# Rotary halves read across partitions, adds on GpSimd, and a reordered attention loop

## The diff under test

- The two swapped projections go. The channels of queries and keys are ordered with all even ones in rows 0 to 63 and all odd ones in rows 64 to 127, so that the partner of a channel lies 64 rows away: VectorE reads the other half from PSUM in two instructions of 64 rows each. GpSimd makes the two adds that end the rotation.
- Weights times values of a group run one step later on TensorE, and the transposes of the normalised tokens two steps behind; the stages of all engines are put into another order.
- The rounding of the weights' high half goes from ScalarE to GpSimd, in seven pieces instead of five and from step 2 instead of 4. The splitting of the biases goes from VectorE to GpSimd.
- The maxima over all partitions, before an all-reduce of GpSimd, are joined by a DMA to DRAM, a DMA that spreads the row over all partitions, and a maximum on VectorE.
- The first scatters are issued from step 12 on, four in a step up to step 15 (before: from step 11, five in a step up to step 16).
- Twelve shared pairs instead of ten run ahead of the routed ones, and 20 instead of 22 behind them.
- The inputs of odd groups are loaded into the end of another buffer, in two halves; the first two small loads are issued by ScalarE's queue.

The core of the diff:

```diff
-SJA = 10
+SJA = 12
...
-WGROUPS = 5
-WFIRST = 4
+WGROUPS = 7
+WFIRST = 2
...
-        k_ps, ks_ps = pre_ps[:, 1, 0, :], pre_ps[:, 1, 1, :]
-        v_ps, pv_ps = q_ps, ks_ps
+        q_ps, v_ps = pre_ps[:, 0, 0, :], pre_ps[:, 0, 1, :]
+        k_ps, pv_ps = pre_ps[:, 1, 0, :], pre_ps[:, 1, 1, :]
         s_ps, t1_ps = xp_ps[:, 0, :], xp_ps[:, 1, :]
...
+            def split_biases(i):
+                rest, part, kept = (biasw[:, 4 * n:4 * n + 4, :] for n in range(3))
+                part16 = bias[:]
+                eng.wait_ge(s_folded, 1)
+                link_b(nc.gpsimd.tensor_tensor(rowb[:, 3, :], rowb[:, 3, :], rowb[:, 4, :], ALU.add))
+                link_b(nc.gpsimd.tensor_copy(rest, rowb[:, 0:4, :]))
+                for k in range(BPARTS):
+                    link_b(nc.gpsimd.tensor_copy(part16, rest))
+                    link_b(nc.gpsimd.tensor_copy(part, part16))
+                    link_b(nc.gpsimd.tensor_tensor(rest, rest, part, ALU.subtract))
+                    link_b(nc.gpsimd.tensor_scalar(part, part, ident[0:BPARTS, k:k + 1], None, ALU.mult))
+                    if k == 0:
+                        link_b(nc.gpsimd.tensor_copy(kept, part))
+                    else:
+                        link_b(nc.gpsimd.tensor_tensor(kept, kept, part, ALU.add))
+                nc.gpsimd.tensor_copy(bias[:], kept).then_inc(s_bias, 1)
...
+            def spread(n, c):
+                nc.gpsimd.dma_start(maxima[n], mx[:, c]).then_inc(s_mxout[n], 16)
+                eng.wait_ge(s_mxout[n], 16)
+                nc.gpsimd.dma_start(mxrows[n], maxima[n].rearrange("(o p) n -> o p n", o=1).to_broadcast([P, P, c.stop - c.start])
+                                    ).then_inc(s_mxall[n], 16)
...
+            def rope_q(g):
+                done(eng, s_s, g)
+                done(eng, s_parts, 4 * g + 2)
+                nc.gpsimd.tensor_tensor(q_t, rparts[:, 0], rparts[:, 1], ALU.add).then_inc(s_ropeq, 1)
+
+            def rope_k(g):
+                done(eng, s_parts, 4 * g + 4)
+                nc.gpsimd.tensor_tensor(k_t, rparts[:, 2], rparts[:, 3], ALU.add).then_inc(s_ropek, 1)
+
+            def w_high(i):
+                g = i - WFIRST
+                if g == 0:
+                    eng.wait_ge(s_scales, 1)
+                c = split_columns(g)
+                for n, scale in ((0, up[:, 0:1]), (1, up[:, 2:3])):
+                    last = nc.gpsimd.tensor_scalar(whi[:, n, c], w32[:, n, c], scale, None, ALU.mult)
+                last.then_inc(s_whi, 1)
...
-            first_step = PART_GROUPS[0] + 3
-            per_step = 5
-
-            def scatter_four(i):
+            first_step = PART_GROUPS[0] + 4
+            per_step = 4
+
+            def scatter_two(i):
                 if i == first_step:
                     start_scatter(0)
-                for n in range(4):
+                for n in range(2):
                     scatter((i - first_step) * per_step + n)
 
-            def scatter_one(i):
-                scatter((i - first_step) * per_step + 4)
-
-            pipeline([(rstd2, -1), (scatter_four, 0, at(first_step, NG)), (join_gate, 0, at(0)), (join_maxima, 0, at(3)), (rstd1, 2),
-                      (scatter_one, 0, at(first_step, NG))])
-            for n in range((NG + 1 - first_step) * per_step, PART_B[0] * TOP):
+            def scatter_more(i):
+                for n in range(2, per_step):
+                    scatter((i - first_step) * per_step + n)
+
+            pipeline([(rstd1, 1), (rope_q, 0), (rope_k, 0), (split_biases, 0, at(-1)), (spread_gate, 0, at(-1)), (scatter_two, 0, at(first_step, NG - 1)),
+                      (rstd2, -1), (w_high, 0, at(WFIRST, WFIRST + WGROUPS - 1)), (spread_maxima, 0, at(1)),
+                      (scatter_more, 0, at(first_step, NG - 1))])
+            for n in range((NG - first_step) * per_step, PART_B[0] * TOP):
                 scatter(n)
...
             def qk(g):
+                done(eng, s_lnt, g + 1)
+                done(eng, s_parts, 4 * g)
+                nc.tensor.matmul(q_ps[:, 0:GT], wmat[:, 0, :], ln_t, start=True, stop=True).then_inc(s_qk, 1)
+                nc.tensor.matmul(k_ps[:, 0:GT], wmat[:, 1, :], ln_t, start=True, stop=True).then_inc(s_qk, 1)
+
+            def v_mm(g):
+                eng.wait_ge(s_folded, 1)
+                done(eng, s_v, g)
                 if g == 0:
-                    eng.wait_ge(s_bias, 1)
-                done(eng, s_lnt, g + 1)
-                done(eng, s_v, g)
-                nc.tensor.matmul(q_ps[:, 0:GT], wmat[:, 0, :], ln_t, start=True, stop=True).then_inc(s_qk, 1)
-                done(eng, s_lg, g - 2)
-                nc.tensor.matmul(qs_ps[:, 0:GT], wmat[:, 1, :], ln_t, start=True, stop=True).then_inc(s_qk, 1)
-                nc.tensor.matmul(k_ps[:, 0:GT], wmat[:, 2, :], ln_t, start=True, stop=True).then_inc(s_qk, 1)
-                done(eng, s_h2, g)
...
-            def v_mm(g):
-                done(eng, s_rp, 4 * g + 1)
-                add_bias(v_ps, 1)
+                    add_bias_row(v_ps, 1)
+                else:
+                    add_bias(v_ps, 1)
...
             def pv(g):
-                done(eng, s_rp, 4 * (g + 1))
+                if g == 0:
+                    eng.wait_ge(s_bias, 1)
+                done(eng, s_h2, g)
+                done(eng, s_lg, min(g - 1, NG - 2))
...
-            pipeline([(qk, 0), (ranks_early, 0, at(RANK_STEP)), (v_mm, 0), (h_first, 2), (s_mm, 0), (h_rest, 2), (fold_once, 0, at(-2)), (t2, -1), (lg, -2), (t1, 1), (pv, 0)],
-                     last=NG - 1)
+            pipeline([(qk, 0), (ranks_early, 0, at(RANK_STEP)), (pv, -1), (v_mm, 0), (t2, -2), (h_first, 2), (s_mm, 0), (t1, 1), (lg, -2), (h_rest, 2),
+                      (fold_once, 0, at(-2))], last=NG - 1)
...
             eng.wait_ge(s_wlo, WGROUPS)
+            eng.wait_ge(s_parts, 4 * NG)
             eng.wait_ge(s_v, NG)
-            eng.wait_ge(s_lg, NG - 2)
             units(pe_step, -2, -1)
-            lg(NG - 2)
+            pv(NG - 1)
+            t2(NG - 2)
             eng.wait_ge(s_h2, NG)
             units(pe_step, -1, 0)
+            lg(NG - 2)
             t2(NG - 1)
...
-            pipeline([(v_out, 0), (ln_out, 1), (softplus_abs, 0), (softplus_log, 0),
-                      (h_out, 2), (ln_t_out, 1), (x_t_out, -1), (logits_out, -2), (w_high, 0, at(WFIRST, WFIRST + WGROUPS - 1))], last=NG - 1)
+            pipeline([(v_out, 0), (ln_out, 1), (x_t_out, -2), (softplus_abs, 0), (softplus_log, 0),
+                      (ln_t_out, 1), (h_out, 2), (logits_out, -2)], last=NG - 1)
...
+            def join(n, lo, hi):
+                link(nc.vector.tensor_reduce(mxall[:, lo:hi], mxrows[n].rearrange("p q n -> p n q"), X, ALU.max))
 
...
-            def rope_part(g, n):
-                done(eng, s_qk, 4 * g + n + 1)
-                src = (q_ps, qs_ps, k_ps, ks_ps)[n]
-                nc.vector.scalar_tensor_tensor(
-                    rparts[:, n].rearrange("p (b t) -> p b t", t=T), src[:, 0:GT].rearrange("p (b t) -> p b t", t=T),
-                    colb[:, n:n + 1], rope[:, n:n + 1, :].to_broadcast([P, GROUP, T]), ALU.add, ALU.mult).then_inc(s_rp, 1)
-
-            def rope_q(g):
+            def rope_part(g, n, src, part):
+                dst = rparts[:, part].rearrange("p (b t) -> p b t", t=T)
+                for lo, hi in ((0, P),) if part % 2 == 0 else ((0, P // 2), (P // 2, P)):
+                    c = slice(lo, hi) if part % 2 == 0 else slice(P // 2 - lo, P - lo)
+                    last = nc.vector.scalar_tensor_tensor(
+                        dst[lo:hi], src[c, 0:GT].rearrange("p (b t) -> p b t", t=T), colb[c, n:n + 1],
+                        rope[c, part:part + 1, :].to_broadcast([hi - lo, GROUP, T]), ALU.add, ALU.mult)
+                last.then_inc(s_parts, 1)
+
+            def parts_q(g):
                 if g == 0:
                     eng.wait_ge(s_att2, 16 * N_ATT2)
-                done(eng, s_rope, 2 * g)
-                rope_part(g, 0)
-
-            def rope_qs(g):
-                rope_part(g, 1)
-                done(eng, s_s, g)
-                done(eng, s_rp, 4 * g + 2)
-                nc.vector.tensor_tensor(q_t, rparts[:, 0], rparts[:, 1], ALU.add).then_inc(s_rope, 1)
-
-            def rope_k(g):
-                rope_part(g, 2)
-                rope_part(g, 3)
-                done(eng, s_rp, 4 * g + 4)
-                nc.vector.tensor_tensor(k_t, rparts[:, 2], rparts[:, 3], ALU.add).then_inc(s_rope, 1)
+                done(eng, s_ropeq, g)
+                done(eng, s_qk, 2 * g + 1)
+                rope_part(g, 0, q_ps, 0)
+                rope_part(g, 0, q_ps, 1)
+
+            def parts_k(g):
+                done(eng, s_ropek, g)
+                done(eng, s_qk, 2 * g + 2)
+                rope_part(g, 1, k_ps, 2)
+                rope_part(g, 1, k_ps, 3)
...
-            def x_out(g):
+            def x_norm(g):
...
+
+            def x_split(g):
...
```

(84 more changed lines are left out.)

97 lines of the change are left out of this document (37 added, 60 removed).

## What the kernel has to compute

```python
def _tok_ref(input, weight, bias):                    # h, (64, 125, 128)
    spliced = jnp.concatenate([input[:, i:i + N, :] for i in range(3)], axis=-1)[:, ::3, :]
    return jnp.einsum('bnk,ok->bno', spliced, weight) + bias

def _rotate(z, cos, sin):
    zp = z.reshape(Bz, Tz, Cz // 2, 2)
    z0, z1 = (zp[..., 0], zp[..., 1])
    return jnp.stack([cos * z0 - sin * z1, sin * z0 + cos * z1], axis=-1).reshape(Bz, Tz, Cz)

def _attn_ref(x, Wk, bk, Wq, bq, Wv, bv, Wp, bp):
    k = _rotate(x @ Wk + bk, cos, sin)
    q = _rotate(x @ Wq + bq, cos, sin)
    v = x @ Wv + bv
    wei = jnp.einsum('btc,bsc->bts', k, q) * Cx ** (-0.5)
    wei = jax.nn.softplus(jnp.where(mask, wei, -jnp.inf))
    return (wei @ v) @ Wp + bp

def _ffn_ref(x, ...):                                 # 2 shared experts for all, 8 routed, top 2
    hs = jax.nn.gelu(jnp.einsum('td,nfd->ntf', t, sw1) + sb1[:, None, :], approximate=False)
    shared = jnp.einsum('ntf,ndf->td', hs, sw2) + sb2.sum(axis=0)
    probs = jax.nn.softmax(t @ gate_w.T + gate_b, axis=-1)
    top_v, top_i = jax.lax.top_k(probs, K)
    cw = jnp.zeros_like(probs).at[jnp.arange(T)[:, None], top_i].add(top_v)
    hr = jax.nn.gelu(jnp.einsum('td,efd->etf', t, rw1) + rb1[:, None, :], approximate=False)
    oe = jnp.einsum('etf,edf->etd', hr, rw2) + rb2[:, None, :]
    return (shared + jnp.einsum('etd,te->td', oe, cw)).reshape(b, s, d)

h = _tok_ref(x, tok_weight, tok_bias)
h = h + _attn_ref(_layernorm(h), ...)
h = h + _ffn_ref(_layernorm(h), ...)
```

## The kernel as it stood

| | before |
|---|---|
| median of 3 runs | 731.8 us (731.58 to 739.81) |
| the profiled execution's own time | 732.28 us |
| span in its profile | 730.4 us |
| mean granted TensorE clock | 0.949 |
| TensorE (PE) busy | 637.5 us, 87% |
| VectorE (DVE) busy | 579.2 us, 79% |
| ScalarE (ACT) busy | 470.2 us, 64% |
| GpSimd (POOL) busy | 430.6 us, 59% |

### Profiler output for the unedited kernel

How to read it: one execution, slowest core, us unless ns; L and a number is a source line. 1 busy time by engine, 2 the same in 40 slices (tenths; PEclk the granted TensorE clock), 3 DMA queues, 4 the chain that set the end, 5 groups by cost and what they waited for, 6 DMA issues and landing times.

```text
span 730.4 us, 19168 instructions
## 1 busy us (share of the span) xinstructions
PE 637.5 (87%) x6890; PEld 549.0 (75%) x6890; DVE 579.2 (79%) x1133; ACT 470.2 (64%) x927; POOL 430.6 (59%) x333
## 2 busy tenths in 40 slices
PE   4777969989799779873999999799999999999982
PEld 3455656766576468762999999698999999999982
DVE  0869859989887868980788888588999989999973
ACT  1234435664335367772888888587888888888870
POOL 0111112111166766787888688068888888888883
PEclk9899989999899989995999999899999999999996
DMA  7704626463423124112444444244444433222121
GB/s 284 264 0 137 199 85 221 138 219 122 136 78 100 39 60 129 50 38 66 108 129 126 122 130 114 77 119 120 131 127 127 106 103 81 52 61 65 49 67 49
DMA packets 108144, 80.87 MB, mean 111 GB/s; under 512 B 20178, under 2 KB 103442, under 8 KB 107797
## 3 DMA queue, kind: packets, MB, share of 16 engines
q1 hardware_dynamic: 86565, 62.14, 27.7%
q0 software_dynamic: 20480, 16.68, 9.4%
q10 hardware_dynamic: 1008, 0.82, 0.4%
HBM read 41.98 MB, written 37.36 MB: 109 GB/s over the span
## 4 chain that ended last, share of the span: by engine, by line
POOL 40%; PE 25%; issue 15%; DVE 13%; DMA 3%; ACT 3%; POOLq 0%; DVEq 0%; SPq 0%; ACTq 0%
POOL x_slots L450 21%; POOL w L459 17%; DVE flow L1005 2%; PE y_ps L518 2%; PE pre_ps L587 2%; PE y_ps L664 2%; PE y_ps L665 2%; PE y_ps L666 2%; PE pre_ps L650 2%; PE pre_ps L651 2%; PE pre_ps L652 2%; DVE st L973 1%; PE xp_ps L578 1%; DMA w<-y_slots,pos 1%; DVE mx L944 1%
## 5 line engine op out<-in xcount | busy, mean ns | idle before, releaser
L838 ACT ACTIVATE flow<-pre_ps,b,down 128x256 f32<-128x256 f32 (+1 forms) x576 | 277.2, 561 | 36.0 <-DVE flow L1195 12.5
L459 POOL DMA_INDIRECT w<-y_slots,pos x128 | 203.7, 1592 | 59.7 <-issue 38.4
L664 PE MATMUL y_ps<-whi,flow 128*128 (+1 forms) x1152 | 208.5, 224 | 9.5 <-DVE flow L1195 9.4
L450 POOL DMA_INDIRECT x_slots<-w,pos x128 | 185.0, 1445 | 53.6 <-issue 46.7
L665 PE MATMUL y_ps<-wlo,flow 128*128 (+1 forms) x1152 | 206.8, 222 | 0.0
L666 PE MATMUL y_ps<-whi,flow 128*128 (+1 forms) x1152 | 206.6, 222 | 0.0
L1195 DVE SCALAR_TENSOR_TENSOR flow<-flow,up 128x1024 f16<-128x1024 f32 (+1 forms) x144 | 182.3, 1266 | 0.4
L1188 DVE TENSOR_SCALAR flow<-flow,up 128x1024 f16<-128x1024 f32 (+1 forms) x144 | 115.5, 802 | 64.5 <-PE y_ps L666 34.9
L664 PEld LDWEIGHTS y_ps<-whi,flow 128*128 128x128 f16 (+1 forms) x1152 | 135.2, 117 | 16.3 <-DVE flow L1195 10.1
L665 PEld LDWEIGHTS y_ps<-wlo,flow 128*128 128x128 f16 (+1 forms) x1152 | 135.3, 117 | 0.9
L666 PEld LDWEIGHTS y_ps<-whi,flow 128*128 128x128 f16 (+1 forms) x1152 | 135.4, 118 | 0.0
(11 more groups left out here) (160 smaller groups left out, 1108.3 us busy)
## 6 DMA issues: line engine op xcount, KB each, us to landing
x_slots<-zeros SPq DMA_DIRECT2D x40, 256.0 KB, 5.5
xr_in<-x_slots SPq DMA_DIRECT2D x80, 128.0 KB
y_slots<-flow SPq DMA_DIRECT2D x80, 128.0 KB
flow<-in_x SPq DMA_DIRECT2D x12, 750.0 KB, 6.9
w<-in_rw SPq DMA_DIRECT2D x2, 2048.0 KB, 10.9
x_tok<-xsplit SPq DMA_DIRECT2D x16, 250.0 KB
out<-h_all SPq DMA_DIRECT2D x16, 250.0 KB
h_all<-in_x SPq DMA_DIRECT2D x4, 750.0 KB, 8.0
```

The lines of the kernel that those rows point to most:

```text
L450: nc.gpsimd.indirect_dma_start(x_slots[h], bass.IndirectOffsetOnAxis(ap=pos[0:T, b, k:k + 1], axis=0), rows_all[0:T, b, :], None).then_inc ...
L459: nc.gpsimd.indirect_dma_start(gat[0:T, g % GBUF, b, k, :], None, y_slots[h], bass.IndirectOffsetOnAxis(ap=pos[0:T, g * GROUP + b, k:k + 1 ...
L664: nc.tensor.matmul(dsts[t], h, hi, start=first and f == 0, stop=False)
L838: last = nc.scalar.activation(gel[:, par, f * TILE:f * TILE + n], pre_ps[:, par, f // 2, (f % 2) * TILE:(f % 2) * TILE + n], ACT.Gelu, bia ...
```

## Timing with the edit

Run time went up by 3.9%.

| | before | after |
|---|---|---|
| median | 732.1 us | 762.1 us (760.7 to 765.0) |
| ratio | | 1.039 (95% interval 1.031 to 1.046) |
| span of the profiled execution | 730.4 us | 759.8 us |
| mean granted TensorE clock, as a share of 2.4 GHz | 0.949 | 0.905 |
| first softplus weights of the attention loop | 38.9 us | 54.6 us |

The lower rows of the table give starts of single instructions in the two traces. The loop begins 16 us late and ends 20 us late, and the first routed tile is 36 us late. Behind it 5 us come back: 2.3 us up to the first gather and 2.7 us in the row of gathers.

A forecast was written before the change was run, and what follows sets the result against it. The prediction took VectorE to bound the attention loop before mid-span, and GpSimd's scatters, then gathers, to bound what follows. It summed 732 - 25 (earlier loop end) + 15 (scatters left over) = 722 us, between 703 and 744.

The forecast's parts named there:

- VectorE bounds the attention loop, and dropping two projections from TensorE gives nothing by itself: Attention loop before mid-span: VectorE busy 46.7 of 50 us, its net change +0.1 us a step; TensorE loses 2 us of 12.9.
- The loop ends 25 us earlier: End of the attention loop: put 25 us earlier by using VectorE's idle time.
- The same step, the pace of the loop: VectorE's idle time: most of 13 us where maxima are joined, some 5 us of bias splitting ahead, a few later.
- Fewer scatters in the loop cost 15 us after it: GpSimd after the loop: 112 scatters remain instead of 104, 208 us instead of 194, given as 15 us more.
- Two more shared pairs in the middle shorten nothing at the end: Pairs fill idle TensorE time mid-kernel; those taken from the end lay beside 141 us of gathers, so nothing shortens there.
- The way to a slower kernel that the prediction named: GpSimd's adds between rope and scores hold the step at 13 us: 747 us; slower by over 2% had chance 0.13.

## Afterwards

### Why the prediction was wrong

The forecast was 722 us, between 703 and 744; 762.1 us were measured. It rested on four steps, and the second one failed.

- **VectorE bounds the attention loop, and dropping two projections from TensorE gives nothing by itself: right outside the steps that hold scatters, as far as the runs show.** An extra rope instruction takes the same 0.74 us for 64 rows as one for 128, so two of them cost about what VectorE saves by its two adds of 0.68 us. With the adds put back on VectorE, and the bias splitting, the rounding and the scatters' schedule undone in both kernels, the time rose from 732.1 to 743.2 us (9 us by the ratios to the kernel before). The 2 us a step that TensorE was freed of became a wait for the add on GpSimd: 43 us in 15 steps. No run dropped the projections alone.
- **The loop ends 25 us earlier: wrong, and the step that failed.** It ended 20 us later, 45 us beside the forecast. These 45 us, a microsecond more than forecast for scatters, and 5 us that came back behind the first routed tile make up the miss of 40 us to within a microsecond. The forecast took work off VectorE and ScalarE and put what it costs on GpSimd, and what stands behind it there, at nothing. The bias splitting, 7.7 us of VectorE (19.4 to 27.0 us in the trace before), became 18.1 us of GpSimd, followed by a wait of 7.1 us for the store of the gate's maxima. GpSimd goes through its list in order, so the reciprocal root that the second group needs came at 46.7 us instead of 28.7, and the first softplus weights at 54.6 us instead of 38.9. With the splitting alone put back on VectorE the first weights came at 46.6 us, and the kernel took 754.6 us, 7.5 less. The other half of the late start stayed, since the new order puts 5.7 us of weight maxima ahead of the second group's statistics on VectorE, and the new form of the splitting is 2 us longer there; no run undid these.
- **The same step, the pace of the loop: right at first, then wrong.** The first four steps did gain 7 us (from the first to the fifth weights 59.8 us instead of 67.0), in the place where the kernel before joined its maxima by an all-reduce. VectorE's wait of 6.6 us behind it is gone from the trace; that the new joins did it was not tried. The next eleven steps lost 11 us. GpSimd's rounding of 128x736 elements takes 2.1 us twice a step, and beside it VectorE's normalising instruction takes 0.54 us instead of 0.34 and its cast 0.83 instead of 0.43. With the rounding alone back on ScalarE the normalising instruction took 0.34 us again, the loop was 3.9 us shorter, and the kernel took 756.7 us, 5.4 less. The Trainium skill states in GPSIMD Engine Reference, section Specifications, that GpSimd shares its interfaces to SBUF, the on-chip memory, with VectorE; the stretched instructions agree with that, though no row here shows the interface itself. VectorE's wait of a microsecond a step for GpSimd's root of the second normalisation, new in this kernel, stayed; what it costs was not tried by itself outside the scatter steps.
- **Fewer scatters in the loop cost 15 us after it: right in mechanism and size.** When the loop's last weights were made, 15 scatters had been issued instead of 24, and each cost 1.85 us behind the loop; from the loop's end to the first routed tile 16 us more passed than before. With the old schedule alone put back (from step 11, five a step) the kernel took 751.8 us, 10.3 less; 16.5 us were gained behind the loop, and 2.5 us of that went back into longer steps.
- **Two more shared pairs in the middle shorten nothing at the end: nearly so, on a reading that was off.** The prediction took the gathers to begin at 578 us, once the last routed tile is stored. In the trace before, the 128 gathers of both halves are one row without a break from 477.9 to 719.1 us, and the last store of a routed tile, issued at 590.9 us, holds none of them up. The end follows the first gather, which comes 139 us behind the first routed tile (137 us in the kernel after). From the first routed tile to the last gather the kernel now takes 375.3 us instead of 380.3; that may be the pairs' doing, but the pairs were not tried by themselves.

The way to a slower kernel that the prediction named, scores waiting for the adds on GpSimd at an unchanged step of 13 us, gave 747 us. The wait is there, but it was not the cause: with the three other moves undone, the adds moved back to VectorE made the kernel slower. The step was not 13 us either: in the kernel before, most steps from one group's weights to the next took 13.1 to 14.4 us.

The main cause of the measured outcome is therefore the work given to GpSimd and the order and schedule of its list: the bias splitting and the wait for a DMA ahead of the second group, the rounding beside VectorE, and the scatters held back. The first routed tile came 36 us late (374.4 us instead of 338.8): 16 us by the late start of the loop, 4 us by its length, and 16 us by the scatters left over behind it. With the splitting, the rounding and the scatters' schedule put back together, and all else of the change kept, the kernel took 732.1 us, a ratio of 0.997 (0.993 to 1.000) to the kernel before: the whole 30 us. Of these the start gave 7.9 us, the loop 3.5 us, and the stretch behind the loop 18.1 us.

Undone one by one, the three moves gave 23 us in sum by the medians, and 26 us in the profiled executions. Executions of one kernel lie several microseconds apart (748.8 to 755.1 us with the schedule alone put back), so part of the missing 7 us is spread; the rest was not settled. With the three moves undone the loop still begins 7.9 us later than in the kernel before, and 2 us ahead of the first routed tile and 5 us behind it set that off. So equal times do not mean that the rest of the change does nothing.

TensorE's mean granted clock is a rival that no run tried alone. It was 0.949 before, 0.905 after, and 0.925 with the three moves undone. That last kernel was as fast as the one before at a lower clock, which speaks against the clock as the main cause; what it costs is not shown.

In the steps that hold scatters, GpSimd's list nearly fills the step as well. With the three moves undone and the root that VectorE waits for set ahead of the scatters, two roots, two adds and five scatters filled a step of 13.5 us but for 1 us of waiting. That order cut VectorE's wait from 3.5 to 1.5 us, the loop took 220.4 us instead of 219.5, and the time did not fall (734.3 us after 732.1).

### What to carry to other kernels

Work that is moved to an engine with idle time is priced by that engine's durations and by its place in the engine's list: that GpSimd stood idle for 41% of the span said nothing of the moment at which the next thing in its list was needed. Where an engine goes through a row of equal transfers that the rest of the kernel waits for, each one that a new schedule holds back is paid for behind the loop, less what it saves in the steps: here 16.5 us against 2.5 us. Two kernels with equal times can differ inside by parts that cancel: undo the moves one at a time and then together, and read each stretch anew.

### What the runs showed of the hardware that was not expected

- GpSimd's add of 128x500 float32 took 1.24 us, VectorE's 0.68 us. The Trainium skill gives about 2.6 cycles an element at 1.2 GHz for such an add (GPSIMD Engine Reference, section Elementwise — side-by-side cycle accounting), which makes an estimate of 1.1 us for 500 elements without the fixed part; the trace agrees, with 0.15 us above it.
- GpSimd's instructions were stretched beside VectorE's too. While VectorE made the weights' low halves (0.97 us for each 128x736 piece), GpSimd's sum of 125x4 elements took 0.85 us instead of 0.20, and its power 1.63 us instead of 1.04.
- A scatter took 1.18 us on GpSimd at its shortest and up to 2.2 us beside the expert tiles.
- The store of 128 maxima from GpSimd's queue, issued at 37.8 us, took 7.7 us to land, and the next such store, of 384 maxima at 69 us, 2.4 us. Loads in its way do not explain the 7.7 us: the DMA engines' busy share was 0.00 from 37.8 to 45.5 us. With the bias splitting off GpSimd the store was issued at 19.6 us, while the DMA engines were 92% busy with loads, and took 11.5 us. In each of these runs it was GpSimd's first DMA; why it is slow stays open.
